# Cross-attention with a ternary feed-forward: sixteen batches written out, scores in plain float32, finer loads

## The chip, the cores and the metric

The kernel runs on one core of one Trainium2 chip. A core has five engines that run their own instruction streams and wait for each other on semaphores: TensorE (PE; its loads of the stationary operand are listed apart as PEld), VectorE (DVE), ScalarE (ACT), GpSimd (POOL) and SyncE (SP), which here issues every load and store of data. The metric is the device time of one execution in microseconds.

## The reference, cut to what matters

`x` is 16 batches of 112 rows of 256 numbers, `ctx` 16 batches of 375 rows of 256. All is float32.

```python
def _L0_xattn_ref(input_seq, condition_seq, Wq, bq, Wk, bk, Wv, bv):
    q = jnp.einsum('bsd,ed->bse', input_seq, Wq) + bq
    k = jnp.einsum('btd,ed->bte', condition_seq, Wk) + bk
    v = jnp.einsum('btd,ed->bte', condition_seq, Wv) + bv
    attn = jax.nn.softmax(jnp.einsum('bse,bte->bst', q, k), axis=-1)
    return jnp.einsum('bst,bte->bse', attn, v)

def _L0_ffn_ref(x, weight, gamma, beta):
    xn = layernorm(x) * gamma + beta
    scale = jnp.max(jnp.abs(xn)) / 127       # one maximum over all batches
    xq = jnp.round(xn / scale) * scale
    delta = 0.7 * jnp.mean(jnp.abs(weight))
    mask = jnp.abs(weight) > delta
    alpha = jnp.sum(jnp.abs(weight) * mask) / jnp.sum(mask)
    return jnp.einsum('bsi,oi->bso', xq, alpha * jnp.sign(weight) * mask)

x = x + _L0_xattn_ref(layernorm(x), ctx, Wq, bq, Wk, bk, Wv, bv)
return x + _L0_ffn_ref(layernorm(x), weight, gamma, beta)
```

The softmax is not scaled, and the one maximum over all batches stands between the attention and the last product.

## The kernel before, in words

**One batch.** The weights of query and key are first multiplied with each other (`qk`), so that the scores are a product of the projected, normalised `xn` with the raw context. The work on a batch is: normalise x on DVE (`xn`, with `rstd` by a power on POOL), transpose on PE, project (`ps_q_t`, L386, for two batches at once), multiply with the transposed context (`ps_scores`, L366), negative row maximum on DVE (`neg_max`), exponential on ACT (`probs`), three transposes (`ps_probs_t`, L354), product with the context (`ps_o_t`, L426), value product (`ps_att`, L399), residual on DVE (`x1`), second normalisation (`z`, L650, on DVE), transpose (`ps_z_t`, L417), gamma and beta on ACT (`y_t`), a running maximum on DVE.

**Split products.** Projection, scores and value product are made of operands split into a rounded part and a rest (type F32R, names ending in `_hi` and `_lo`): hi·hi, hi·lo, lo·hi, each over two halves of the 256 columns, six products where a plain one has two. So each batch of transposed context is first rounded by ACT (`ctx_t_hi`, L526) and the rest made by POOL (`ctx_t_lo`, L296), each over 128 x 750. The query gets the same by ACT (L539) and DVE (`q_t_lo`, L641). The context product is plain float32, and so is `qk` (L444).

**Order.** Each engine has its instructions in an order written by hand, by rounds (`tick`). PE's round t is: transposes of the probabilities of batch t, scores of t+1, in every second round the projection of two batches, value product of t-1, transposes of xn(t+4) and z(t-3), context product of t. Rounds 4 to 12 (to 10 on some engines) run in a loop of two rounds per pass (`Fori`), the others are written out.

**Loads.** SP issues all loads on one queue. `ctx_t_sb` (the transposed context) and `ctx_sb` have two buffers each. The load of the transposed context of batch b waits until POOL has made `ctx_t_lo` of b-2, the load of the context until the context product of b-2 is done. The query and key weights come in one transfer, x in four.

**Start and tail.** Ten products of a tile of ones (L433) stand first on PE, and eleven and six more in the tail. After the last batch comes the global maximum, its reciprocal (`act_inv`), the rounding of `y_t` in nine pieces shared by DVE, ACT and POOL, the last product (L515) piece by piece, and the last sum, seven pieces on DVE (L852) and two on POOL by way of ACT.

Of the kernel before, what the change touches and what calls it, by code (L numbers as in the profile page):

```python
# [13 lines left out]
P = 128  # L14
# [9 lines left out]
def cross_attention_then_ternary_ffn(nc, x, ctx, ctx_t, wqk, wvf, bv, out):  # L24
# [5 lines left out]
    assert SK == KT * TP and TP <= P and D == KD * P and SQ <= P  # L30
    ROWS = B * SQ
    W2 = KD * D
    PAIRS = B // 2

    ctx_rows = ctx.rearrange("b (p j) d -> b p (j d)", j=KT)

    with ExitStack() as stack:
# [9 lines left out]

        wqk_sb = sb("wqk_sb", [P, 2 * W2 + KD])
        wvf_sb = sb("wvf_sb", [P, 2 * W2 + 2 * KD])
        bv_all = sb("bv_all", [SQ, D])  # L50
        wq = wqk_sb[:, 0:W2].rearrange("p (k d) -> p k d", k=KD)
        wk = wqk_sb[:, W2:2 * W2].rearrange("p (k d) -> p k d", k=KD)
        bq = wqk_sb[:, 2 * W2:2 * W2 + KD]
        wv_t = wvf_sb[:, 0:W2]
        w_t = wvf_sb[:, W2:2 * W2]
        gamma = wvf_sb[:, 2 * W2:2 * W2 + KD]
        beta = wvf_sb[:, 2 * W2 + KD:2 * W2 + 2 * KD]
        ident = sb("ident", [P, P])
        ones = sb("ones", [P, P])
        minus_half = sb("minus_half", [SQ, 1])  # L60
        eps1, eps2 = sb("eps1", [SQ, 1]), sb("eps2", [SQ, 1])
        gamma_n = sb("gamma_n", [P, KD])


# [4 lines left out]

        x_sb = sb("x_sb", [SQ, B, D])  # L70
        x1_sb = sb("x1_sb", [SQ, B, D])
        y_t = sb("y_t", [P, KD, ROWS])
        ctx_t_sb = sb("ctx_t_sb", [P, 2, KD * SK])
        SKE = SK + SK % 2
        ctx_t_hi, ctx_t_lo = sb("ctx_t_hi", [P, 2, KD, SKE], F32R), sb("ctx_t_lo", [P, 2, KD, SKE], F32R)
        ctx_sb = sb("ctx_sb", [TP, 2, KT, D])


        xn = sb("xn", [SQ, 2, D])
        xn_t_hi, xn_t_lo = sb("xn_t_hi", [P, KD, 2, SQ], F32R), sb("xn_t_lo", [P, KD, 2, SQ], F32R)  # L80
        q_t_hi, q_t_lo = sb("q_t_hi", [P, KD, 2, SQ], F32R), sb("q_t_lo", [P, KD, 2, SQ], F32R)
        probs = sb("probs", [SQ, 2, SK])
        probs_t = sb("probs_t", [TP, 2, KT, SQ])
        o_t_hi, o_t_lo = sb("o_t_hi", [P, KD * SQ], F32R), sb("o_t_lo", [P, KD * SQ], F32R)
        xbv = sb("xbv", [SQ, 2, D])
        z = sb("z", [SQ, 2, D])
        stats1 = sb("stats1", [SQ, 2, 6])
        stats2 = sb("stats2", [SQ, 2, 6])
        mv1 = sb("mv1", [SQ, 2, 2])
        mv2 = sb("mv2", [SQ, 2, 2])  # L90
        ve1 = sb("ve1", [SQ, 2])
        ve2 = sb("ve2", [SQ, 2])
        rstd1 = sb("rstd1", [SQ, 2])
        rstd2 = sb("rstd2", [SQ, 2])
        neg_max = sb("neg_max", [SQ, 2])
        row_sum = sb("row_sum", [SQ, 2])
        inv_sum = sb("inv_sum", [SQ, 2])


        w_abs = sb("w_abs", [P, W2])  # L100
        w_sign = sb("w_sign", [P, W2])
        w_sum = sb("w_sum", [P, 1])
        w_delta = sb("w_delta", [P, 1])
        w_kept = sb("w_kept", [P, W2])
# [782 lines left out]
```

## Time and profile before

| | |
|---|---|
| median of three runs | 114.81 us (113.98 to 115.93) |
| span of the profiled execution | 114.2 us, taken as its own time |
| PE, PEld busy | 98.7 us (86%), 90.0 us (79%) |
| DVE, ACT, POOL busy | 89.5 us (78%), 62.2 us (54%), 67.9 us (59%) |
| moved | 17.23 MB, 151 GB/s in the mean |

The busy shares are means over stages with different limits, so the trace is read by stretches: the start until the first score product (0 to 12.9), the first two batches (to 31.7), the middle (to the end of the last context product, 96.3), the chain to the reciprocal of the global maximum and the last sums. Consecutive products on PE overlap in the records, so the price of a step there is the difference between its start and the next one's.

### The profile page before, as it was taken

How to read it: one execution, taken by the hardware profiler on the slowest of the kernel's cores; microseconds unless marked ns; L12 is line 12 of the kernel's file. 1: busy time of each engine (PE TensorE's matmuls, PEld its weight loads, DVE VectorE, ACT ScalarE, POOL GpSimd, SP SyncE). 2: the span in 40 equal slices, each digit the busy share in tenths (PEclk: the TensorE clock that was granted, in tenths of full speed). 3: DMA queues.
4: the chain of work that ended last, by engine and by line, in shares of the span. 5: the costliest groups of instructions: out<-in, count | busy, mean ns of one | idle time of the engine just before them, and what ended most of it. 6: DMA issues, size and time to landing. Idle time of an engine off the chain costs nothing.

```text
span 114.2 us, 2489 instructions
## 1 busy us (share of the span) xinstructions
PE 98.7 (86%) x713; PEld 90.0 (79%) x713; DVE 89.5 (78%) x237; ACT 62.2 (54%) x160; POOL 67.9 (59%) x116
## 2 busy tenths in 40 slices
PE   6886879619999999998998998998999999999940
PEld 6766579418999899897997997987989998878520
DVE  0447983618989999999999999999788878669830
ACT  4034675443418185783965868483885575427320
POOL 3222840825698594788688877959869543207440
PEclk9999999985599999999999999999999999999999
DMA  4999699554425354434535354464522230000785
GB/s 104 273 315 297 159 224 269 155 177 157 143 105 159 107 195 148 153 89 186 170 136 171 138 172 135 137 200 143 164 111 85 85 120 0 0 6 0 229 251 162
DMA packets 8600, 17.23 MB, mean 151 GB/s; under 512 B 592, under 2 KB 4288, under 8 KB 8592
## 3 DMA queue, kind: packets, MB, share of 16 engines
q1 hardware_dynamic: 8592, 17.13, 49.4%
q8 instruction: 4, 0.07, 0.2%
q14 instruction: 4, 0.03, 0.1%
HBM read 15.29 MB, written 1.84 MB: 150 GB/s over the span
## 4 chain that ended last, share of the span: by engine, by line
DVE 27%; PE 27%; issue 15%; DMA 15%; POOL 6%; ACT 3%; DVEq 2%; POOLq 1%; SPq 1%; ACTq 0%
PE ps_o_t L426 9%; DMA ctx_t_sb<-ctx_t 8%; DMA x_sb<-x 7%; PE ps_scores L366 4%; DVE z L650 4%; PE ps_att L399 4%; DVE q_t_lo L641 3%; DVE x_sb L761 3%; DVE stats L725 3%; DVE xn L657 2%; DVE stats L666 2%; DVE neg_max L687 2%; PE ps_scores L433 2%; PE ps_probs_t L354 2%; POOL rstd L322 2%
## 5 line engine op out<-in xcount | busy, mean ns | idle before, releaser
L296 POOL TENSOR_TENSOR ctx_t_lo<-ctx_t_sb,ctx_t_hi 128x750 fp32r<-128x750 f32 x15 | 24.8, 1650 | 5.4 <-ACT ctx_t_hi L526 5.4
L426 PE MATMUL ps_o_t<-probs_t,ctx_sb 125*128 125x112 f32 x192 | 25.5, 285 | 0.3 <-issue 0.3
L426 PEld LDWEIGHTS ps_o_t<-probs_t,ctx_sb 125*128 125x128 f32 x192 | 23.9, 200 | 0.7 <-issue 0.7
L526 ACT CAST ctx_t_hi<-ctx_t_sb 128x750 fp32r<-128x750 f32 x16 | 13.2, 826 | 7.5 <-DMA ctx_t_sb<-ctx_t 7.5
L650 DVE TENSOR_SCALAR z<-x_sb,mv,rstd 112x256 f32<-112x256 f32 (+1 forms) x16 | 15.2, 949 | 1.1 <-issue 1.0
L546 ACT ACTIVATE probs<-ps_scores,neg_max 112x375 f32<-112x375 f32 x16 | 9.2, 574 | 12.4 <-DVE neg_max L687 12.4
L553 ACT ACTIVATE y_t<-ps_z_t,wvf_sb,gamma_n 128x112 f32 (+1 forms) x31 | 12.3, 454 | 3.5 <-PE ps_z_t L417 2.7
L313 POOL TENSOR_TENSOR xbv<-x_sb,bv_all 112x256 f32<-112x256 f32 x16 | 13.3, 834 | 0.0
L657 DVE TENSOR_SCALAR xn<-x_sb,mv,rstd 112x256 f32<-112x256 f32 (+1 forms) x16 | 11.9, 743 | 1.3 <-POOL rstd L309 1.2
L307 POOL TENSOR_TENSOR ve<-mv,eps 112x1 f32<-112x1 f32 x16 | 3.6, 227 | 15.4 <-DVE mv L670 15.4
L539 ACT ACTIVATE q_t_hi<-ps_q_t,qk_b 128x224 fp32r<-128x224 f32 x15 | 5.9, 443 | 9.3 <-PE ps_q_t L386 9.3
L320 POOL TENSOR_TENSOR ve<-mv,eps 112x1 f32<-112x1 f32 x16 | 3.1, 194 | 12.5 <-DVE mv L729 12.5
L366 PE MATMUL ps_scores<-ctx_t_hi,q_t_hi 128*112 128x376 f32 x32 | 9.7, 386 | 0.5 <-ACT q_t_hi L539 0.5
L666 DVE BATCH_NORM_STATS2 stats<-x_sb 112x6 f32<-112x256 f32 (+1 forms) x16 | 6.7, 418 | 4.2 <-DMA x_sb<-x 4.2
L309 POOL TENSOR_TENSOR rstd<-ve,minus_half 112x1 f32<-112x1 f32 x16 | 9.2, 576 | 1.3
L322 POOL TENSOR_TENSOR rstd<-ve,minus_half 112x1 f32<-112x1 f32 x16 | 9.2, 575 | 1.3
L354 PE MATMUL ps_probs_t<-ident,probs 112*125 112x112 f32 x48 | 8.6, 289 | 1.6 <-ACT probs L546 1.6
L735 DVE TENSOR_TENSOR o_t_lo<-ps_o_t,o_t_hi 128x224 fp32r<-128x224 f32 x16 | 6.1, 379 | 4.8 <-ACT o_t_hi L561 4.5
L399 PE MATMUL ps_att<-wv_hi,o_t_hi 128*112 128x256 f32 x32 | 6.9, 298 | 2.7 <-ACT o_t_hi L561 2.6
L687 DVE TENSOR_REDUCE neg_max<-ps_scores 112x1 f32<-112x375 f32 x16 | 8.5, 534 | 0.6 <-PE ps_scores L366 0.5
L354 PEld LDWEIGHTS ps_probs_t<-ident,probs 112*125 112x125 f32 x48 | 6.8, 197 | 2.4 <-ACT probs L546 2.1
L366 PE MATMUL ps_scores<-ctx_t_lo,q_t_hi 128*112 128x376 f32 x32 | 8.3, 343 | 0.0
(142 smaller groups left out, 234.8 us busy)
## 6 DMA issues: line engine op xcount, KB each, us to landing
ctx_t_sb<-ctx_t SPq DMA_DIRECT2D x16, 375.0 KB, 4.8
ctx_sb<-ctx SPq DMA_DIRECT2D x16, 375.0 KB
out<-out_sb SPq DMA_DIRECT2D x7, 224.0 KB, 2.6
x_sb<-x SPq DMA_DIRECT2D x2, 448.0 KB, 10.3
x_sb<-x SPq DMA_DIRECT2D x1, 672.0 KB, 10.9
wvf_sb<-wvf SPq DMA_DIRECT2D x1, 514.0 KB, 11.1
wqk_sb<-wqk SPq DMA_DIRECT2D x1, 513.0 KB, 4.2
x_sb<-x SPq DMA_DIRECT2D x1, 224.0 KB, 2.7
```

The costliest lines, as they stand in the source:

```text
L296: nc.gpsimd.tensor_tensor(ctx_t_lo[:, par, :, 0:SK], ctx_t_sb[:, par, :].rearrange("p (k t) -> p k t", k=KD), ctx_t_hi[:, par, :, 0:SK].bi ...
L313: nc.gpsimd.tensor_tensor(xbv[:, par, :], xb(t), bv_all[:, :], ALU.add).then_inc(xbv_ready, 1)
L322: nc.gpsimd.tensor_tensor(rstd2[:, p:p + 1], ve2[:, p:p + 1], minus_half[:, :], ALU.pow).then_inc(rstd2_ready, 1)
L354: last = nc.tensor.transpose(ps_probs_t[0:TP, j * SQ:(j + 1) * SQ], probs[:, par, j * TP:(j + 1) * TP], ident[0:SQ, 0:SQ])
L366: last = nc.tensor.matmul(ps_scores[other][0:SQ, 0:SKE], q[:, k, other, :], c[:, other, k, :], start=(i == 0 and k == 0), stop=(i == 2 and ...
L399: last = nc.tensor.matmul(ps_att[0:SQ, 0:D], o[:, k * SQ:(k + 1) * SQ], w[:, k, :], start=(i == 0 and k == 0), stop=(i == 2 and k == KD - 1))
L426: last = nc.tensor.matmul(ps_o_t[:, m * SQ:(m + 1) * SQ], ctx_sb[:, par, j, m * P:(m + 1) * P], probs_t[:, par, j, :], start=(j == 0), sto ...
L526: nc.scalar.copy(ctx_t_hi[:, other, :, 0:SK], ctx_t_sb[:, other, :].rearrange("p (k t) -> p k t", k=KD))\
L553: last = nc.scalar.activation(y_cols(b, k), ps_z_t[:, k * SQ:(k + 1) * SQ], ACT.Identity, bias=beta[:, k:k + 1], scale=gamma_n[:, k:k + 1])
L650: nc.vector.tensor_scalar(z[:, par, :], x1b(b), mv2[:, par, 0:1], rstd2[:, par:par + 1], ALU.subtract, ALU.mult).then_inc(z_ready, 1)
L657: nc.vector.tensor_scalar(xn[:, other, :], xb(t + 5), mv1[:, other, 0:1], rstd1[:, other:other + 1], ALU.subtract, ALU.mult).then_inc(xn_r ...
L687: nc.vector.tensor_reduce(neg_max[:, other:other + 1], ps_scores[other][0:SQ, 0:SK], AX.X, ALU.max, negate=True).then_inc(neg_max_ready, 1)
```

## The change

All 16 batches are written out, without loops. The scores are two plain float32 products on the loaded context itself, so `ctx_t_hi`, `ctx_t_lo` and `q_t_lo` are gone. Five buffers hold transposed context, four the context, whose load is cut into 112 and 13 rows. The query and key weights come in four transfers, the value and feed-forward weights in two, x in seven, all in the order of use. Batches are projected in the groups of `GROUPS`: the first five plain (`PLAIN`), the last two, of four batches each, split as before. `z` goes to ACT, with a bias of minus mean times rstd that DVE makes (`shift`), except for batch 15. DVE adds the epsilons that POOL added. POOL keeps the powers, the sum of x and the value bias, and one split of the weights, and begins each round with a wait for `neg_max` of batch t+1. The last context product is copied and multiplied on by halves, all nine last sums are on DVE, and of the products of ones only five at the start stay.

```diff
+    GROUPS = [(0, 1), (1, 2), (2, 4), (4, 6), (6, 8), (8, 12), (12, 16)]
+    PLAIN = 5
+    RT, RC = 5, 4
+    X_PARTS = [(0, 1), (1, 2), (2, 4), (4, 6), (6, 8), (8, 12), (12, 16)]
+    Z_ON_DVE = 15
+    ROUND_BY = {"dve": (0, 2), "act": (1, 3, 4, 5, 6, 7, 8)}
...
-            def load_ctx_t(b, par):
-                at_least(sp, ctx_t_lo_ready, b - 1)
-                sp.dma_start(ctx_t_sb[:, par, :], of_batch(ctx_t, b)).then_inc(ctx_t_in[par], 16)
-
-            def load_ctx(b, par):
-                at_least(sp, o_t_in_psum, b - 1)
-                sp.dma_start(ctx_sb[:, par, :, :].rearrange("p j d -> p (j d)"), of_batch(ctx_rows, b)).then_inc(ctx_in[par], 16)
+            def load_ctx_t(b):
+                at_least(sp, scores_ready, b - RT + 1)
+                sp.dma_start(ctx_t_sb[:, b % RT, :], ctx_t[b]).then_inc(ctx_t_in[b % RT], 16)
+            def load_ctx(b):
+                at_least(sp, o_in_psum, b - RC + 1)
+                sp.dma_start(ctx_sb[0:TP16, b % RC, :], ctx_rows[b][0:TP16, :]).then_inc(ctx_in[b % RC], 16)
+                sp.dma_start(ctx_sb[TP16:TP, b % RC, :], ctx_rows[b][TP16:TP, :]).then_inc(ctx_in[b % RC], 16)
...
+            for t in range(1, B + 1):
+                pool.wait_ge(neg_max_ready, min(t + 2, B))
...
+                root_x1(t - 1)
...
+            def scores(b):
+                if b >= B:
+                    return
+                at_least(pe, probs_ready, b - 1)
+                pe.wait_ge(ctx_t_in[b % RT], 16 * (b // RT + 1))
+                g = group(b)
+                for k in range(KD):
+                    pe.wait_ge(q_ready[g], k + 1)
+                    last = nc.tensor.matmul(ps_sc[b % 2][0:SQ, 0:SK], q_t[:, g % 2, k, q_cols(b)],
+                                            ctx_t_sb[:, b % RT, k * SK:(k + 1) * SK], start=(k == 0), stop=(k == KD - 1))
+                last.then_inc(scores_ready, 1)
...
-            keep_warm(ps_z_t, 10)
+            keep_warm(ps_z, 5)
...
+            PROJECT_AT = {0: 2, 1: 3, 3: 4, 6: 5, 10: 6}
+            XN_AT = {2: 4, 4: 5, 5: 6, 7: 7, 9: 8}
+            for t in range(B):
+                transpose_probs(t)
+                if t == 1:
+                    attend(0)
+                    transpose_xn(3)
+                scores(t + 1)
+                if t > 1:
+                    attend(t - 1)
...
+                context_of(t)
...
+                if t < B - 1:
+                    transpose_z(t - 2)
...
```

**One round on PE, middle of the kernel.** `ps_scores` (now `ps_sc`) holds the scores, `ps_o_t` (`ps_o`) the context product, `ps_probs_t` (`ps_pt`) the transposed probabilities. Before:

```order
L354 MATMUL ps_probs_t<-ident,probs 125x112 [waits probs_t_ready,probs_ready]
L354 MATMUL ps_probs_t<-ident,probs 125x112 x2
L366 MATMUL ps_scores<-ctx_t_hi,q_t_hi 112x376 [waits q_t_hi_ready,probs_ready,ctx_t_lo_ready]
L366 MATMUL ps_scores<-ctx_t_hi,q_t_hi 112x376 [waits q_t_hi_ready]
L366 MATMUL ps_scores<-ctx_t_lo,q_t_hi 112x376 x2
L366 MATMUL ps_scores<-ctx_t_hi,q_t_lo 112x376 [waits q_t_lo_ready] x2
L399 MATMUL ps_att<-wv_hi,o_t_hi 112x256 [waits x1_ready,o_t_hi_ready]
```

And of the change:

```order
L358 MATMUL ps_pt<-ident,probs 125x112 [waits probs_t_ready,probs_ready]
L358 MATMUL ps_pt<-ident,probs 125x112 x2
L348 MATMUL ps_sc<-ctx_t_sb,q_t 112x375 [waits q_ready4,ctx_t_in1,probs_ready]
L348 MATMUL ps_sc<-ctx_t_sb,q_t 112x375 [waits q_ready4]
L391 MATMUL ps_att<-wv_hi,o_hi 112x256 [waits x1_ready,o_hi_ready]
```

Six score products have become two, and their wait for `ctx_t_lo` on POOL has become a wait for the load itself (`ctx_t_in1`). The order around them is the same.

**The start of SP's queue.** `wqk_sb` is the weights of query and key, `ctx_t_sb` transposed context. Before:

```order
L232 DMA x_sb<-x 112x2x256
L246 DMA wqk_sb<-wqk 128x1026
L232 DMA x_sb<-x 112x4x256
L239 DMA ctx_t_sb<-ctx_t 128x750 x2
L250 DMA wvf_sb<-wvf 128x1028
L243 DMA ctx_sb<-ctx 125x768
L232 DMA x_sb<-x 112x4x256
L239 DMA ctx_t_sb<-ctx_t 128x750 [waits ctx_t_lo_ready]
```

And of the change:

```order
L187 DMA x_sb<-x 112x256
L201 DMA wqk_sb<-wqk 128x258
L202 DMA wqk_sb<-wqk 128x256
L203 DMA wqk_sb<-wqk 128x256
L204 DMA wqk_sb<-wqk 128x256
L187 DMA x_sb<-x 112x256
L192 DMA ctx_t_sb<-ctx_t 128x750
L187 DMA x_sb<-x 112x2x256
L192 DMA ctx_t_sb<-ctx_t 128x750
L196 DMA ctx_sb<-ctx 112x768
L197 DMA ctx_sb<-ctx 13x768
```

The first wait on the queue stood at the eighth issue, the third load of transposed context; in the change no wait stands among the issues up to there.

**ACT at the first batches.** `o_t_hi` (now `o_hi`) is the rounded context product of batch 0, on which the value product waits. Before:

```order
L564 COPY probs_t<-ps_probs_t 125x336 [waits probs_t_in_psum]
L526 CAST ctx_t_hi<-ctx_t_sb 128x2x375 [waits scores_ready,ctx_t_in0]
L539 ACTIVATE q_t_hi<-ps_q_t,qk_b 128x224 [waits q_t_in_psum] x2
L546 ACTIVATE probs,row_sum<-ps_scores,neg_max 112x375 [waits neg_max_ready]
L532 CAST xn_t_hi<-ps_xn_t 128x2x112 [waits xn_t_in_psum]
L526 CAST ctx_t_hi<-ctx_t_sb 128x2x375 [waits scores_ready,ctx_t_in1]
L561 CAST o_t_hi<-ps_o_t 128x224 [waits o_t_in_psum]
```

And of the change:

```order
L561 COPY probs_t<-ps_pt 125x336 [waits probs_t_in_psum]
L532 COPY xn_t_f<-ps_xn 128x2x224 [waits xn_t_in_psum]
L553 ACTIVATE probs,row_sum<-ps_sc,neg_max 112x375 [waits neg_max_ready]
L612 CAST wv_hi<-wv_sb 128x512 [waits wv_in]
L568 CAST o_hi<-ps_o 128x224 [waits o_in_psum]
```

Two rounding copies that waited for loads of later batches have gone from ahead of the copy of batch 0; one that waits for the value weights stands there now.

## Rows read from the trace of the kernel before

**Rows 1.** Windows by stage: stretch, length, busy by engine (instructions), PEclk, DMA share, GB/s

```profile
0.00:12.90 12.90, 9.26 (x54) 8.30 (x55) 5.91 (x18) 4.90 (x10) 4.37 (x24) 1.00 0.83 237
12.90:31.70 18.80, 14.30 (x81) 12.91 (x82) 12.41 (x33) 9.21 (x25) 9.83 (x14) 0.82 0.67 183
31.70:96.30 64.60, 62.02 (x491) 58.94 (x490) 60.69 (x162) 41.80 (x114) 47.56 (x71) 1.00 0.42 137
```

**Rows 2.** Chain of waits, front: start us, length us, what

```profile
14.87 9.25 DMA ctx_t_sb<-ctx_t
...
27.62 2.56 PE ps_o_t L426 x12
```

**Rows 3.** Timeline of ACT and PE: start, length, instruction, idle before and releaser

```profile
24.14 0.82 ACT L526 CAST ctx_t_hi<-ctx_t_sb 128x750 fp32r<-128x750 f32 x1 [2.94 <-DMA ctx_t_sb<-ctx_t]
...
25.35 0.74 PE L399 MATMUL ps_att<-wv_hi,o_t_hi 128*112 128x256 f32 x2 [2.56 <-ACT o_t_hi L561]
```

**Rows 4.** Windows, one microsecond behind that idle stretch

```profile
27.00:28.00 1.00, 1.00 (x5) 1.00 (x6) 0.90 (x3) 0.58 (x3) 0.00 (x0) 0.50 0.40 135
```

**Rows 5.** Timeline of PE, two batches of the middle

```profile
52.00 0.48 PE L386 MATMUL ps_q_t<-xn_t_hi,qk_hi 128*128 128x224 f32 x2 [0.54 <-DVE xn_t_lo L634]
...
53.44 0.39 PE L399 MATMUL ps_att<-wv_hi,o_t_hi 128*112 128x256 f32 x2
...
54.14 0.35 PE L406 MATMUL ps_xn_t<-ident,xn 112*128 112x112 f32 x2
54.34 0.35 PE L417 MATMUL ps_z_t<-ident,z 112*128 112x112 f32 x2
54.53 1.50 PE L426 MATMUL ps_o_t<-probs_t,ctx_sb 125*128 125x112 f32 x12
55.87 0.49 PE L354 MATMUL ps_probs_t<-ident,probs 112*125 112x112 f32 x3
56.13 0.58 PE L366 MATMUL ps_scores<-ctx_t_hi,q_t_hi 128*112 128x376 f32 x2
...
57.23 0.40 PE L399 MATMUL ps_att<-wv_hi,o_t_hi 128*112 128x256 f32 x2
...
61.62 0.48 PE L386 MATMUL ps_q_t<-xn_t_hi,qk_hi 128*128 128x224 f32 x2 [0.46 <-DVE xn_t_lo L634]
```

**Rows 6.** Groups of the page: busy us, mean ns, idle before and releaser

```profile
L296 POOL TENSOR_TENSOR ctx_t_lo<-ctx_t_sb,ctx_t_hi 128x750 fp32r<-128x750 f32 x15 | 24.8, 1650 | 5.4 <-ACT ctx_t_hi L526 5.4
...
L526 ACT CAST ctx_t_hi<-ctx_t_sb 128x750 fp32r<-128x750 f32 x16 | 13.2, 826 | 7.5 <-DMA ctx_t_sb<-ctx_t 7.5
L650 DVE TENSOR_SCALAR z<-x_sb,mv,rstd 112x256 f32<-112x256 f32 (+1 forms) x16 | 15.2, 949 | 1.1 <-issue 1.0
L546 ACT ACTIVATE probs<-ps_scores,neg_max 112x375 f32<-112x375 f32 x16 | 9.2, 574 | 12.4 <-DVE neg_max L687 12.4
```

**Rows 7.** Product of the query weights: PE's timeline, then its group by form

```profile
5.93 1.04 PE L444 MATMUL ps_scores<-wqk_sb 128*128 128x256 f32 x4
...
L444 PE MATMUL ps_scores<-wqk_sb 128*128 128x256 f32 x8 | 2.1, 383 | 0.0
```

**Rows 8.** DMA issues: KB each, median us from issue to landing

```profile
wqk_sb<-wqk SPq DMA_DIRECT2D x1, 513.0 KB, 4.2
```

**Rows 9.** Timeline of the tail, DVE and ACT

```profile
96.36 0.34 ACT L561 CAST o_t_hi<-ps_o_t 128x224 fp32r<-128x224 f32 x1 [0.29 <-PE ps_o_t L426]
...
100.02 0.41 DVE L650 TENSOR_SCALAR z<-x_sb,mv,rstd 112x256 f32<-112x256 f32 x1 [0.72 <-issue]
...
103.23 0.16 DVE L838 RECIPROCAL act_inv<-act_scale 128x1 f32<-128x1 f32 x1
...
109.83 0.75 DVE L852 SCALAR_TENSOR_TENSOR out_sb<-ps_scores,out_scale,x_sb 112x512 f32<-112x512 f32 x1 [1.10 <-PE ps_scores L515]
```

**Rows 10.** Timeline of PE, products of ones at start and end

```profile
1.06 4.15 PE L433 MATMUL ps_z_t<-ones 128*128 128x128 f32 x20 [1.06 <-DVE ones L629]
...
102.38 1.50 PE L433 MATMUL ps_o_t<-ones 128*128 128x128 f32 x12
```

More of the change, by code:

```diff
@@ L70, in cross_attention_then_ternary_ffn @@
         x_sb = sb("x_sb", [SQ, B, D])
+        out_sb = x_sb
         x1_sb = sb("x1_sb", [SQ, B, D])
         y_t = sb("y_t", [P, KD, ROWS])
[L73 to L80, printed above, removed]
@@ L192, in after_piece @@
+        finished, ffn_in_psum, stored = sem("finished"), sem("ffn_in_psum"), sem("stored")
+        def at_least(eng, semaphore, n):
+            if n > 0:
+                eng.wait_ge(semaphore, n)
         def after_piece(semaphores, by, n):
-            name = next(e for e, pairs in by.items() if n in pairs)
+            name = next(e for e, pieces in by.items() if n in pieces)
             return semaphores[name], by[name].index(n) + 1
-        def have(b, lo, hi):
-            return not isinstance(b, int) or lo <= b <= hi
@@ L201, in ticks @@
-        def ticks(eng, first, loop_first, loop_last, last, tick):
-            for t in range(first, loop_first):
-                tick(t, t % 2)
-            with eng.Fori(loop_first // 2, loop_last // 2) as pair:
-                tick(2 * pair, 0)
-                tick(2 * pair + 1, 1)
-            for t in range(loop_last, last):
-                tick(t, t % 2)
-        def xb(b):
-            return x_sb[:, b, :] if isinstance(b, int) else x_sb[:, bass.ds(b, 1), :].rearrange("p o d -> p (o d)")
@@ new lines, in transpose_z @@
+            def transpose_z(b):
+                if not 0 <= b < B:
+                    return
+                pe.wait_ge(z_ready, b + 1)
+                u = next(n for n, (lo, hi) in enumerate(UNITS) if lo <= b < hi)
+                lo, hi = UNITS[u]
+                if b == 0:
+                    pe.wait_ge(q_ready[1], KD)
+                if b == lo:
+                    at_least(pe, y_ready, u)
+                for k in range(KD):
+                    to = ps_xn if b == B - 1 and k == 1 else ps_z
+                    at = (k * (hi - lo) + b - lo) * SQ
+                    last = nc.tensor.transpose(to[:, at:at + SQ], z[:, b % 2, k * P:(k + 1) * P], ident[0:SQ, 0:SQ])
+                last.then_inc(z_in_psum, 1)
@@ new lines, in normalise, with affine @@
+            def normalise(b):
+                if not 0 <= b < Z_ON_DVE:
+                    return
+                act.wait_ge(shift2_ready, b + 1)
+                at_least(act, z_in_psum, b - 1)
+                nc.scalar.activation(z[:, b % 2, :], x1_sb[:, b, :], ACT.Identity, bias=shift2[:, b:b + 1],
+                                     scale=rstd2[:, b:b + 1]).then_inc(z_ready, 1)
+            def affine(u):
+                lo, hi = UNITS[u]
+                act.wait_ge(z_in_psum, hi)
+                n = (hi - lo) * SQ
+                for k in range(KD if hi < B else 1):
+                    last = nc.scalar.activation(y_t[:, k, lo * SQ:hi * SQ], ps_z[:, k * n:(k + 1) * n], ACT.Identity,
+                                                bias=beta[:, k:k + 1], scale=gamma_n[:, k:k + 1])
+                last.then_inc(y_ready, 1)
```

1142 lines of the change are left out of this document (575 added, 567 removed).

## The prediction

> **What bounds the kernel now.** I read the stage windows first [rows 1]: PE, DVE and ACT busy and PEclk of three stretches. The long middle, 31.7 to 96.3 us, has PE busy 62.0 and DVE 60.7 of 64.6 us: both engines are nearly full. The stretch ahead of it, 12.9 to 31.7, has PE busy 14.3 of 18.8 at a mean granted clock of 0.82. So there are three targets: the front, the middle, and the tail behind 96.3, where little but one dependent chain runs.
>
> The front's loss has a cause in the chain of waits [rows 2]: one context load issued at 14.87 takes 9.25 us. The timeline shows who stood behind it [rows 3]: ScalarE waited 2.94 us for it in front of its rounding copy ctx_t_hi, the copy o_t_hi of batch 0 (L561) is queued behind that copy on the same engine, and PE idled 2.56 us for o_t_hi. After that idle stretch the clock column reads 0.50, the lower level of 1.2 GHz [rows 4], so the next steps run at half speed too. The second context product therefore ends only at 27.62 + 2.56 = 30.18 us [rows 2]. I call this moment A; E is the end of the last context product, 96.3 [rows 9].
>
> In the middle, two batches on PE [rows 5] give a price list by differences of starts: projection of two batches 1.44 (52.00 to 53.44), value product 0.70, transposes of xn 0.20 and of z 0.19, context product 1.34, transposes of probs 0.26, score product 1.10. One pair takes 9.62, and these sum to 1.44 + 2 x 3.79 = 9.02; 0.6 is lost, most of it the 0.46 wait for DVE's xn_t_lo in the last row. DVE is late because its own instructions are stretched: z takes 949 ns in the mean [rows 6], against 0.41 us for the undisturbed one in the tail [rows 9], while POOL is occupied 24.8 us by ctx_t_lo [rows 6].
>
> **The change, part by part.**
>
> *Scores in plain float32.* The passes ctx_t_hi (ScalarE, 13.2 us) and ctx_t_lo (POOL, 24.8 us) over each batch's context go [rows 6], and with them the wait of [rows 3]: a late context load can now hold PE only, not ScalarE's queue. Six reduced-precision products of 376 columns become two plain ones of 375, each recorded as two passes, as the context's six are (x12 in [rows 5]). No plain product of that width is in the trace. The nearest is that of the query weights [rows 7]: four passes of 256 columns in 1.04 us, each 0.38 long, so three steps in 0.66, 0.22 per pass. By columns that is 0.32 for 375, four of them 1.29 us: 0.19 more than 1.10. Bounds: below, the 1.10 of now; above, the 1.34 / 12 per 112 columns of the context product [rows 5], which gives 0.375 per pass and 1.50. I take 1.29, the row nearest in columns. It lies on PE's path for each batch.
>
> *Projection.* Batches 0 and 1 alone, then three pairs in plain float32: eight passes of 224 columns, 0.22 x 224 / 256 = 0.19 each, 1.54 against 1.44. The last eight batches go in two groups of four, 12 passes of 448 columns; passes of 224 cost 0.12 and of 376 0.183 [rows 5], so 448 some 0.213: 2.56 per group against 2 x 1.44. It nearly cancels.
>
> *DVE, ScalarE, POOL.* z leaves DVE for ScalarE, 0.95 each [rows 6], 13 us for the 14 batches of the middle; q_t_lo goes too and is not counted. Added are three one-column instructions per batch; the one-column reciprocal takes 0.16 [rows 9], so 14 x 3 x 0.16, 7. DVE falls from 60.7 to 55 or less in a middle that lasts over 60: no longer a bound. ScalarE gains 16 z; the 375-column exponential at 0.57 [rows 6] bounds one from above, 9 us in all against the 13.2 that leave, and it had 41.8 of 64.6 [rows 1]. z is taken two rounds later by PE, so a late one costs nothing until it is some 7 us late. POOL loses its longest instruction but gets a wait: each round begins with neg_max of the next batch, and the bias sum and the power for z are queued behind it. z waits for that power; its two rounds cover it, so I cost the wait at nothing. If the cover were gone, each round would pay the delay of the maximum itself.
>
> *Loads.* SP issues in order of use into five buffers of transposed context and four of context, so no issue waits before the sixth and the fifth load, and a buffer's release no longer hangs on POOL. Each context load becomes two issues (112 and 13 rows), 16 more on SP, whose queue does nothing else; a buffer is freed some three rounds before its data is used, which covers them. The weights go in four transfers of 128 KB instead of one of 513 that took 4.2 us [rows 8]; the first product on the one transfer began at 5.93 [rows 7]. The four carry the same bytes through the same engines, so I give the last piece 5.3, hardly a gain; ends 4.5 and 6.5.
>
> *The front, walked.* Last weights 5.3; products 1.0 [rows 7], copy, projection of batch 0 and bias 2.3 in all, an estimate (four steps of about half a us), 8.7 for the first score product against 12.9 now, where the second stretch of [rows 1] begins; score 1.3, maximum, exponential and transposes 1.6, 11.6; score of batch 1, transposes and context product 1.3 + 0.4 + 1.3, 14.6; projection of 2 and 3 1.5, probs 0.3, value product 0.7, transposes 0.4, score 1.3, projection of 4 and 5 1.5, context product 1.3: A at 21.7, say 22, against 30.2. Ends: 20 if nothing is late, 26 if each load is as late as now.
>
> *From A to E.* By [rows 5] 13 rounds of 0.26 + 1.29 + 0.70 + 0.19 + 1.34 = 3.78 are 49.1; the last without scores 2.3; five transposes of two xn 2.0; projections 1.54 + 2 x 2.56 = 6.7; weight sums 0.6, an estimate: 60.7 of pure PE. The same list for the kernel before (scores 1.10, six projections of 1.44) is 60.2, and it took 96.3 - 30.2 = 66.1, so 6 were lost to waits. With DVE and POOL relieved I give back more than half: 63, ends 60.7 (no wait) and 66.7 (the same loss). E = 22 + 63 = 85.
>
> *Tail.* Now, by the starts in [rows 9]: o_t_hi to z 3.7, z to act_inv's end 3.4, to the last DVE store product 7.2 (110.58), to the span's end 3.6, 17.9. The last context product is taken in halves and the variance's epsilon is added on DVE: 3.3. Twelve offset products stand before the last transposes on PE: 3.2, no more than 0.2 gained. DVE finishes all nine pieces alone: 0.75 for 512 columns [rows 9], the two of 256 taken at 0.45, 2 x 0.45 + 7 x 0.75 = 6.2; ahead of them it rounds 224 and 448 columns, by the same width 0.35 + 0.75, and a one-column product 0.16: 7.5. Last store 3.5. Sum 17.5, ends 17 and 19.5.
>
> *Clock.* Ten warm-up products become five, and the tail's eleven and six go. [...] The Trainium skill, page TensorE: Matmul & The Clock Gate, section on the clock gate, says that the throttled state is the default and activity releases it. [...] By it the front would be slower than walked, the sum 3 higher. I take the walked front: in the new order weights reach PE soon after its five warm-ups end, and stretches with PE half idle, as 9.3 of 12.9 busy [rows 1], did not lower the clock before.
>
> **Sum.** 22 + 63 + 17.5 = 102.5 against the profiled span of 114.2, whose own time I take as that span, nothing being shown around it. The median of the runs is 114.8, 0.6 above; carried over, **103**.
>
> **The rivals.**
> 1. *Loads don't land in the order of their issue.* All go through one queue and share the engines; a transfer ahead can be slow while a later one moves. For it: 9.25 us in [rows 2]. Against: it was issued at 14.87 only, since its buffer had to be released by POOL first; with five buffers it goes out some 9 us earlier. Price: A at 26 and the middle's waits for context 0.5: 106.5.
> 2. *The clock.* Front 3 more. In the tail the steps on PE (value product 0.7, transposes) double, 1.5; the nine pieces' 32 half-precision passes and the 16 of the offsets among them, given 0.20 each as in [rows 10], take 9.6 in place of the 7.5 of DVE: 2 more. 103 + 6.5 = 109.5.
> 3. *Slower: plain score passes don't overlap.* If a 375-column pass costs its full length, 0.38 x 375 / 256 = 0.56, a score product is 2.24, 0.95 more. 13 rounds give 12.4, projections 1.1, the front some 4.5: 121. It decides from about 0.9 per round on. Against it stand the context's 12 passes in 1.50 [rows 5] and the weights' four in 1.04, which do overlap.
>
> **Chances.** Forecast 0.72, with 99.5 to 106.5 as its own range (A 20 to 24, middle 61 to 65.5); loads 0.11; clock 0.13; no overlap 0.04. A measurement here tells some 2% from no change (112.5 to 117.1). Faster: forecast, loads and 0.09 of the clock, 0.92. Same: the clock's upper end, 0.04. Slower: 0.04. The range 99 to 108.5 takes in most of the forecast, nearly all of the loads' case and a part of the clock's, 0.8.
>
> **What the profile will show.** A first score product near 8.7 and the second context product ending near 22; score products starting to next step in 1.29; rounds of about 4.6 on PE with DVE under 90% busy in them; z on ScalarE under 0.6; E near 85; a tail of 17.5 with the clock column at 1.00. The forecast is wrong if PE waits for ctx_t_sb or ctx_sb past 22 us, if the clock column or the length of the early passes shows the lower level past 8 us, or if the rounds exceed 5 us, in which case an in-order wait on DVE or ScalarE, not PE's work, sets the pace.

## The result, and the profile after

| | before | changed |
|---|---|---|
| median of six runs each | 116.0 us (113.98 to 117.22) | 104.25 us (103.83 to 105.78) |
| ratio to before | | 0.910 (0.904 to 0.916) |
| profiled execution | span 114.2 | span 102.3, its own time 104.28 |

Ratios here and below compare undisturbed runs alone, and where a profiled execution was not one of these, the shortest span of its run is given beside its own. The prediction, 103 (99 to 108.5), holds the time. The spans fit more closely than the times (102.5 forecast, 102.3 measured): the profiled execution's own time is 2.0 above its span, where I had taken the two as equal and added 0.6 from a median.

The windows of the changed kernel, cut at the moments of the prediction (first score product, A, E, the reciprocal); columns as in [rows 1]:

```profile
0.00:11.10 11.10, 9.96 (x39) 8.41 (x39) 3.74 (x14) 2.54 (x6) 2.02 (x11) 1.00 0.82 219
11.10:24.60 13.50, 13.04 (x83) 11.10 (x83) 8.15 (x29) 6.58 (x18) 3.35 (x4) 1.00 1.06 284
24.60:85.60 61.00, 61.00 (x432) 53.16 (x430) 46.45 (x163) 38.96 (x98) 22.57 (x35) 1.00 0.54 149
85.60:92.20 6.60, 4.51 (x36) 3.82 (x34) 4.86 (x19) 2.99 (x7) 1.10 (x2) 1.00 0.02 5
92.20:102.30 10.10, 5.45 (x44) 4.61 (x44) 6.40 (x13) 4.48 (x7) 0.00 (x0) 1.00 0.60 182
```

From A to E, PE is busy for 61.00 of 61.00 us, against 62.0 of 64.6 in the middle of [rows 1]; DVE has 46.5, where it had 60.7. From the first score product to A the DMA share stands at 1.06: the engines that move data are as full as PE.

The chain of waits of the changed kernel in the middle (start, length, what) consists of PE alone:

```profile
46.18 1.23 PE ps_q L336 x6
47.41 1.22 PE ps_xn L336 x6
48.63 0.19 PE ps_z L422 x2
48.83 0.33 PE ps_pt L358 x3
49.15 1.26 PE ps_sc L348 x4
50.42 0.71 PE ps_att L391 x6
51.13 1.33 PE ps_o L373 x12
```

These answer to the price list of [rows 5]: a score product takes 1.26 (1.29 forecast, 1.10 before), a group of four batches is projected in 2.45 (2.56 forecast). The timeline of PE shows the front:

```profile
1.05 2.50 PE L297 MATMUL ps_z<-ones 128*128 128x128 f32 x10 [1.05 <-DVE ones L789]
3.65 0.98 PE L439 MATMUL ps_att<-wqk_sb 128*128 128x1 f32 x4
4.49 2.05 PE L446 MATMUL ps_sc<-wqk_sb 128*128 128x256 f32 x4
...
7.46 1.94 PE L446 MATMUL ps_sc<-wqk_sb 128*128 128x256 f32 x4
...
11.10 1.49 PE L348 MATMUL ps_sc<-ctx_t_sb,q_t 128*112 128x375 f32 x4
...
23.12 1.49 PE L373 MATMUL ps_o<-probs_t,ctx_sb 125*128 125x112 f32 x12
```

The weight products take 2.05 and 1.94 where [rows 7] had 1.04: PE runs at its lower level, 1.2 GHz, there, although the clock column reads 1.00. A is 23.12 + 1.49 = 24.6, against 30.2. The tail, by the timeline:

```profile
88.82 0.41 DVE L753 TENSOR_SCALAR z<-x_sb,mv,rstd 112x256 f32<-112x256 f32 x1 [0.20 <-POOL rstd L262]
...
92.08 0.16 DVE L873 RECIPROCAL act_inv<-act_scale 128x1 f32<-128x1 f32 x1
...
98.16 0.75 DVE L884 SCALAR_TENSOR_TENSOR x_sb<-ps_sc,out_scale,x_sb 112x512 f32<-112x512 f32 x1
```

From E (85.6): 3.2 to z, 3.4 to the end of the reciprocal, 6.7 to the end of the last sum, 3.4 to the end of the span, 16.7 in all against 17.9 in [rows 9].

### The profile page after: what moved, and what is told of

It reads as the page before. It is cut to its first block, busy times and chain, and to the rows that moved or that the text cites. A ratio compares the mean times of both kernels' runs of the same rounds, so it can differ in the third digit from the quotient of the medians.

```text
span 102.3 us, 1976 instructions
## 1 busy us (share of the span) xinstructions
PE 94.0 (92%) x626; PEld 81.1 (79%) x626; DVE 69.6 (68%) x233; ACT 55.6 (54%) x135; POOL 29.0 (28%) x52
## 4 chain that ended last, share of the span: by engine, by line
PE 90%; DVE 3%; ACT 2%; issue 1%; DVEq 0%
PE ps_o L373 20%; PE ps_sc L348 20%; PE ps_att L391 11%; PE ps_pt L358 6%; PE ps_sc L446 4%; PE ps_xn L311 3%; PE ps_q L325 3%; PE ps_z L422 3%; PE ps_z L297 2%; PE ps_q L336 2%; PE ps_xn L336 2%; PE ps_xn L325 2%; PE ps_att L439 2%; PE ps_sc L519 1%; PE ps_sc L429 1%; PE ps_att L404 1%
## 5 line engine op out<-in xcount | busy, mean ns | idle before, releaser
L373 PE MATMUL ps_o<-probs_t,ctx_sb 125*128 125x112 f32 x186 | 23.2, 274 | 0.0
L348 PE MATMUL ps_sc<-ctx_t_sb,q_t 128*112 128x375 f32 x64 | 22.9, 479 | 0.0
L373 PEld LDWEIGHTS ps_o<-probs_t,ctx_sb 125*128 125x128 f32 x186 | 22.3, 192 | 0.0
L256 POOL TENSOR_TENSOR x_sb<-x_sb,bv_all 112x256 f32<-112x256 f32 x16 | 11.6, 729 | 25.9 <-DVE neg_max L693 25.9
L262 POOL TENSOR_TENSOR rstd<-ve,minus_half 112x1 f32<-112x1 f32 x16 | 8.8, 549 | 18.7 <-DVE ve L737 18.7
L553 ACT ACTIVATE probs<-ps_sc,neg_max 112x375 f32<-112x375 f32 x16 | 9.2, 572 | 8.9 <-DVE neg_max L693 8.9
L348 PEld LDWEIGHTS ps_sc<-ctx_t_sb,q_t 128*112 128x112 f32 x64 | 10.1, 177 | 4.6 <-ACT q_t L546 0.4
L575 ACT ACTIVATE z<-x_sb,shift,rstd 112x256 f32<-112x256 f32 x15 | 9.1, 609 | 3.5 <-DVE shift L744 3.5
L391 PE MATMUL ps_att<-wv_hi,o_hi 128*112 128x256 f32 x30 | 9.9, 410 | 0.0
L655 DVE BATCH_NORM_STATS2 stats<-x_sb 112x6 f32<-112x256 f32 x16 | 6.3, 411 | 3.8 <-DMA x_sb<-x 3.8
L729 DVE BATCH_NORM_STATS2 stats<-x_sb 112x6 f32<-112x256 f32 x16 | 6.8, 427 | 0.5
```

The lines of the kernel that those rows point to most:

```text
L256: nc.gpsimd.tensor_tensor(x1_sb[:, b, :], x_sb[:, b, :], bv_all[:, :], ALU.add).then_inc(xbv_ready, 1)
L262: nc.gpsimd.tensor_tensor(rstd2[:, b:b + 1], ve2[:, b:b + 1], minus_half[:, 0:1], ALU.pow).then_inc(rstd2_ready, 1)
L348: last = nc.tensor.matmul(ps_sc[b % 2][0:SQ, 0:SK], q_t[:, g % 2, k, q_cols(b)], ctx_t_sb[:, b % RT, k * SK:(k + 1) * SK], start=(k == 0), ...
L373: last = nc.tensor.matmul(to, ctx_sb[:, b % RC, j * D + m * P:j * D + (m + 1) * P], probs_t[:, b % 2, j * SQ:(j + 1) * SQ], start=(j == 0) ...
L391: last = nc.tensor.matmul(ps_att[0:SQ, 0:D], o[:, b % 2, k * SQ:(k + 1) * SQ], w[:, k, :], start=(i == 0 and k == 0), stop=(i == 2 and k = ...
L553: nc.scalar.activation(probs[:, b % 2, :], ps_sc[b % 2][0:SQ, 0:SK], ACT.Exp, bias=neg_max[:, b:b + 1], accum_out=row_sum[:, b:b + 1]).the ...
```

## The experiments

The spans in the text are those of the profiled executions. The theory was the prediction's: the late load held the front (depth of buffers), and the passes of the split on POOL, by way of DVE, held the middle. The rivals are named with each run. The runs stand on three chips, and each ratio is to the kernel before on the same chip: one had two buffers, z on DVE, plain scores alone and ten products of ones; one had loops written out, deep buffers, plain scores two batches ahead and plain scores with deep buffers; one had the other four.

**Part by part, in the changed kernel: buffers, z.** Two buffers each:

```diff
-    RT, RC = 5, 4
+    RT, RC = 2, 2
```

> The changed kernel with two buffers each of transposed context and of context instead of five and four. Theory (depth of the loads freed the front): the loads of batches 2 and 3 are issued only when the scores of batches 0 and 1 are done, near 12.5 and 16, and at the present 6.5 us to landing they come at 19 and 22.5, about when they are used, while what is behind them in SP's queue comes later still: PE waits 1 to 3 us ahead of 30 us, span 103.5 to 105.5, and the middle keeps PE full. Rival (the end of the split freed the buffers early, depth is of no use): 102.3, within 0.5.

Span 102.9, ratio 0.907 (0.896 to 0.918). PE waits for no load, and of the 0.6 us 0.2 stand already at the first score product. The theory falls, the rival holds but for 0.1 us: in this order of loads two buffers do.

z back on DVE, for all batches but 14:

```diff
-                if not Z_ON_DVE <= b < B:
+                if not 0 <= b < B or b == B - 2:
```

> The changed kernel with z back on DVE for every batch but 14. Theory (POOL's long pass stretched z, and DVE now has 30% idle): z takes 0.41 us on DVE in place of 0.95, 14 of them 5.7 us more on DVE, less the 2.8 of the one-column shift; PE stays full and the span is 102.3, within 0.7. Rival (that z left DVE is what ended PE's waits): waits of PE for DVE come back, half of the 5 us that the middle won: 104.5 or more.

Span 102.9, ratio 0.899 (0.887 to 0.912); the first score product was 0.7 later, for reasons of the front, and the stretch from 25 to 86 has PE busy 61.0 of 61.0. The group of z:

```profile
L753 DVE TENSOR_SCALAR z<-x_sb,mv,rstd 112x256 f32<-112x256 f32 x15 | 6.2, 411 | 2.5 <-POOL rstd L262 2.5
```

0.41 us in place of the 0.95 of [rows 6]: that z left DVE brought nothing by itself, once POOL's pass is gone.

**POOL's pass put back**, with z on DVE as in the last run:

```diff
+                if t < B - 2:
+                    at_least(pool, extra_ready, t - 1)
+                    nc.gpsimd.tensor_tensor(extra_lo[:, :], extra[:, 0, :], extra[:, 1, :], ALU.subtract).then_inc(extra_ready, 1)
```

> The changed kernel with z on DVE, as in the run on that, and with POOL making an unused difference of 128 x 750 in each of its first 13 rounds, of the form and size of the old ctx_t_lo. Theory (POOL's pass stretches DVE's work on SBUF): z takes 0.8 to 1.2 us again in place of 0.41 and xn 0.6 or more, DVE's busy share rises by 8 to 12 us, and PE gets waits behind it: span 103.5 to 106. Rival 1: the stretch shows, but z's two rounds of slack hide it, span within 0.7 of the run without the pass (102.9). Rival 2: z is stretched by something else and stays at 0.41.

Span 113.6, ratio 1.013 (1.003 to 1.022): 10.7 more than without the pass, which undoes the whole gain. Its group of z, the largest of PE's waits (columns: waiter, released by, us in total, times, longest), and two rows of its timeline:

```profile
L760 DVE TENSOR_SCALAR z<-x_sb,mv,rstd 112x256 f32<-112x256 f32 x15 | 21.6, 1443 | 3.0 <-POOL rstd L265 2.9
```

```profile
PE ps_pt L365 <- ACT probs L560: 4.6, 9, 0.7
```

```profile
47.72 1.51 POOL L298 TENSOR_TENSOR extra_lo<-extra 128x750 fp32r<-128x750 f32 x1
47.79 1.59 DVE L760 TENSOR_SCALAR z<-x_sb,mv,rstd 112x256 f32<-112x256 f32 x1 [0.30 <-POOL rstd L265]
```

The pass ends at 49.23, z at 49.38: z is not slower, it stands still until the pass is over. The kernel before has the same picture, with ends at 50.13 and 50.28:

```profile
48.49 1.64 POOL L296 TENSOR_TENSOR ctx_t_lo<-ctx_t_sb,ctx_t_hi 128x750 fp32r<-128x750 f32 x1
48.81 1.47 DVE L650 TENSOR_SCALAR z<-x_sb,mv,rstd 112x256 f32 x1
```

The Trainium skill, page SBUF — State Buffer, section SBUF: two separate sides, says that a GpSimd instruction and a DVE instruction of certain kinds share a pair of ports under an exclusive lock: the one that starts first holds it for its whole instruction, and the other blocks. The trace agrees that z blocks, with 1.59 us in place of 0.41; that z is of such a kind is not in its rows. DVE's queue is in order, so neg_max, o_lo and xn stand behind z, and PE behind them, by way of the probabilities that ScalarE makes from neg_max: between 25 and 96 it is busy 64.5 of 71.0. That the pass held up POOL's own powers is not the cause: DVE's idle time for them ahead of z is 2.9 us against 2.5.

The theory had the way right and the size wrong, 103.5 to 106. Here 11 of the 13 passes fall on a z and xn keeps its 0.40; in the kernel before it falls on either (0.95 and 0.74 in the mean). So 10.7 us is the price of the pass at this place in the rounds, not what it cost the kernel before.

**Single parts, in the kernel before.** Loops written out, nothing else (the round of [rows 5] in a plain loop instead of `Fori`):

> The kernel before with its loops written out, nothing else. Theory: the loops cost nothing that PE waits for, 113.5 to 115.5. Rival (jumps of the loop cost): 1.5 to 3 us less.

Ratio 0.997 (0.988 to 1.007): the loops cost nothing that can be measured, and A is at 29.2. The same with deep buffers:

```diff
-                at_least(sp, ctx_t_lo_ready, b - 1)
+                at_least(sp, ctx_t_lo_ready, b - 4)
...
-                at_least(sp, o_t_in_psum, b - 1)
+                at_least(sp, o_t_in_psum, b - 3)
```

> The kernel before with loops written out and five and four buffers, split scores kept. Theory (the late load held the front, DVE stretched by POOL holds the middle): the second context product ends 3 to 5 us earlier than 30.2, the 66 us from there to the last one stay, span 109.5 to 111.5, and z still takes 0.9 us. Rival (the split's chain on ACT and POOL holds the front too): 113 to 115.

Span 112.7, ratio 0.991 (0.986 to 0.997); A at 29.7, not 3 to 5 us earlier, and z still takes 1.06. Its timeline, first SP, then ACT and PE:

```profile
6.27 3.66 SPq L244 DMA_DIRECT2D ctx_t_sb<-ctx_t  x1
```

```profile
23.65 0.82 ACT L531 CAST ctx_t_hi<-ctx_t_sb 128x750 fp32r<-128x750 f32 x1 [2.70 <-DMA ctx_t_sb<-ctx_t]
...
24.86 0.74 PE L404 MATMUL ps_att<-wv_hi,o_t_hi 128*112 128x256 f32 x2 [2.32 <-ACT o_t_hi L566]
...
26.91 2.77 PE L431 MATMUL ps_o_t<-probs_t,ctx_sb 125*128 125x112 f32 x12
```

The load that was issued at 14.87 in [rows 2] goes out at 6.27 here, and lands at 23.65 instead of 24.1. Not the buffer made it late, but the transfers themselves.

Plain scores alone, on two buffers:

```diff
-                at_least(sp, ctx_t_lo_ready, b - 1)
+                at_least(sp, scores_ready, b - 1)
...
-                    for i, (q, c) in enumerate(((q_t_hi, ctx_t_hi), (q_t_hi, ctx_t_lo), (q_t_lo, ctx_t_hi))):
+                        last = nc.tensor.matmul(ps_scores[other][0:SQ, 0:SK], q_t_hi[:, k, other, :],
+                                                ctx_t_sb[:, other, k * SK:(k + 1) * SK],
```

> The kernel before with one part of the change alone: scores as two plain float32 products on the loaded context, no ctx_t_hi, ctx_t_lo and q_t_lo; loops, two buffers, order and loads as before. Theory (the split's passes on POOL, ACT and DVE were what PE waited for): z on DVE falls from 0.95 towards 0.41, the middle loses its 6 us of waits and pays 16 x 0.16 = 2.6 for longer score products, the front gains 2 to 4: span 107 to 110 against 114.2. Rival (the new order and the deep loads carry the gain): the scores cost 2.6 and little comes back, 113 to 117.

Span 116.0, ratio 1.018 (1.003 to 1.034): slower, in the rival's range, and both theories missed why. The front first. SP's timeline, then PE's:

```profile
14.76 0.35 SPq L238 DMA_DIRECT2D ctx_t_sb<-ctx_t  x1
```

```profile
22.46 1.56 PE L409 MATMUL ps_o_t<-probs_t,ctx_sb 125*128 125x112 f32 x12 [1.89 <-issue]
...
30.23 1.88 PE L409 MATMUL ps_o_t<-probs_t,ctx_sb 125*128 125x112 f32 x12 [2.39 <-issue]
```

The load of [rows 2] goes out at the same moment as there, 14.76 against 14.87, and yet A is at 24.0 instead of 30.2: no rounding copy on ScalarE waits for that load any more. The loss lies behind A, and a wait of the DMA queue (columns as above) shows where it starts:

```profile
SPq L238 <- PE ps_scores L348: 62.5, 14, 8.5
```

With the split, a buffer of transposed context came free when POOL had made ctx_t_lo, a round and more ahead of the scores; now it comes free with the scores. SP issues in order, so the load of context behind the waiting one goes out late, and PE waits ahead of the context product (9.2 us in all, 1.9 of it before A). One batch less ahead unblocks the queue:

```diff
-        CTX_T_AHEAD = 3
+        CTX_T_AHEAD = 2
```

> The kernel before with plain scores, as in the run before it, and one edit more: transposed context is loaded two batches ahead instead of three, so that on SP's queue the context load of batch b+1 no longer stands behind a load that waits for the scores of b+1. Theory (the plain scores alone lost because that wait blocked the queue): PE's waits ahead of the context product go, some 9 us and the clock dips behind them, and what is left of the middle is PE's own work: span 104 to 107. Rival (two buffers that PE itself frees are too few in any order): waits of the same size stay, 112 to 116.

Span 108.1, ratio 0.950 (0.943 to 0.958), 1.1 above the theory's range: the waits of the middle are gone, as the theory said (from 30 us to E, at 90.15, PE is busy 59.60 of 60.15), one of 1.8 us in the front is left. PE's row for it, which puts A at 25.0, and DVE's group of z:

```profile
22.53 2.50 PE L408 MATMUL ps_o_t<-probs_t,ctx_sb 125*128 125x112 f32 x12 [1.82 <-issue]
```

```profile
L612 DVE TENSOR_SCALAR z<-x_sb,mv,rstd 112x256 f32<-112x256 f32 (+1 forms) x16 | 7.7, 479 | 0.7 <-issue 0.7
```

With the split gone, z takes 0.48 in place of the 0.95 of [rows 6], in the kernel before and on the same engine. With deep buffers in place of that edit (five and four, written out, old order of loads):

> The kernel before with plain scores, loops written out and five buffers of transposed context and four of context; order of rounds and of loads as before. Theory (split and blocked queue were all that PE waited for): span 103.5 to 106.5, the middle at PE's own pace, about 61 us from the second to the last context product; what is left to the changed kernel is its front and tail. Rival (the new order of the rounds is needed too): waits of PE of 3 us or more stay in the middle, 108 or more.

Span 110.8, shortest 108.7, ratio 0.950 (0.939 to 0.961), no better than two: the rival's time, but not its reason. PE's waits stand ahead of 32 us (A is at 25.2), and from 37 on PE is busy 55.8 of 55.9:

```profile
19.91 1.52 PE L353 MATMUL ps_scores<-ctx_t_sb,q_t_hi 128*112 128x375 f32 x4 [1.67 <-DMA ctx_t_sb<-ctx_t]
...
31.66 2.57 PE L414 MATMUL ps_o_t<-probs_t,ctx_sb 125*128 125x112 f32 x12 [2.60 <-issue]
```

Behind the 2.60 the same 12 passes take 2.57 instead of 1.49, the lower level again. So the loads were left to test.

**The loads, in the changed kernel.** Each context load whole:

```diff
-                sp.dma_start(ctx_sb[0:TP16, b % RC, :], ctx_rows[b][0:TP16, :]).then_inc(ctx_in[b % RC], 16)
-                sp.dma_start(ctx_sb[TP16:TP, b % RC, :], ctx_rows[b][TP16:TP, :]).then_inc(ctx_in[b % RC], 16)
+                sp.dma_start(ctx_sb[:, b % RC, :], ctx_rows[b]).then_inc(ctx_in[b % RC], 16)
```

> The changed kernel with each context load as one transfer of 125 rows instead of 112 and 13. Theory (in the run with deep buffers on the old kernel the share of busy DMA engines fell to 0.5 to 0.8 while loads were late and SP's issues took up to 4.8 us, so transfers of 125 rows fill only some of the engines and hold up what is queued behind them): DMA share in the first 25 us falls from 1.0 to below 0.9, PE waits for context and transposed context, the second context product ends at 26 to 30 instead of 24.6, span 104.5 to 108. Rival (the prediction's: the cut in two changes nothing): 102.3, within 0.7.

Span 112.5, shortest 108.9; ratio 0.966 (0.957 to 0.975). Both lie above the theory's 104.5 to 108. The windows of the changed kernel, then of this run, then a row of this run's SP and two of its PE:

```profile
10.00:25.00 15.00, 14.54 (x92) 12.41 (x93) 9.49 (x33) 7.41 (x21) 3.72 (x5) 1.00 1.07 286
```

```profile
10.00:25.00 15.00, 14.04 (x88) 11.64 (x88) 8.08 (x26) 7.16 (x20) 3.18 (x4) 1.00 0.79 197
25.00:40.00 15.00, 11.66 (x74) 9.58 (x72) 8.30 (x34) 8.12 (x21) 5.14 (x8) 0.98 0.71 177
```

```profile
12.73 4.07 SPq L192 DMA_DIRECT2D ctx_t_sb<-ctx_t  x1
```

```profile
23.46 1.49 PE L372 MATMUL ps_o<-probs_t,ctx_sb 125*128 125x112 f32 x12
...
38.54 1.91 PE L347 MATMUL ps_sc<-ctx_t_sb,q_t 128*112 128x375 f32 x4 [1.89 <-issue]
```

In the same 15 us 197 GB/s move with a part of the engines idle, in place of 286 with all of them; an issue on SP takes 4.07 us where the same one takes 0.35 in the changed kernel, and PE waits. It waits past A: A itself is at 25.0, not at the 26 to 30 of the theory, and 5.7 us of waits ahead of context and score products follow it in the profiled execution. The Trainium skill, page DMA: Bandwidth & Descriptors, section on why a DMA increments its semaphore by 16, says that a transfer uses the largest number of engines up to 16 that divides the sizes of its slowest dimension on both sides, here its rows: that makes 5 for 125 rows, 16 for 112 and 13 for 13. The trace agrees as far as the share goes, 0.79 against 1.07; engine by engine it wasn't read.

The order of the loads of the kernel before, all other things as changed (x(n) and ctx_t(n) stand for `load_x(n)` and `load_ctx_t(n)`):

```
x(1) x(2) x(3) ctx_t(0) ctx_t(1) wv wf ctx(0) x(4) x(5) ctx_t(2) bv ctx(1) ctx_t(3) x(6) ctx_t(4) ctx(2) ...
```

> The changed kernel with its loads issued in the order of the kernel before (x and all other weights ahead of context), buffers and the cut in 112 and 13 rows kept. Theory (order of use): the transposed context of batch 2 lands behind 3.7 MB instead of 2.4, at 280 GB/s some 4.5 us later, near 17, and context of batch 1 and transposed context of batch 3 near 19: just ahead of their use at 20.3 and 23.1, so PE waits at most 1 us, span 102.3 to 103.5. Rival (the order is what freed the front): 105 or more.

Span 106.8, shortest 105.0, without an interval. The wait came one batch later than I had looked for it, at the context product of batch 2:

```profile
22.88 1.49 PE L373 MATMUL ps_o<-probs_t,ctx_sb 125*128 125x112 f32 x12
...
29.28 2.54 PE L373 MATMUL ps_o<-probs_t,ctx_sb 125*128 125x112 f32 x12 [2.61 <-issue]
```

A is 24.4, no later than in the changed kernel, and 2.61 us of wait and the slow passes behind it make the loss: between 25 and 40 us the mean granted clock is 0.89. The rival's 105 or more is met, by the shortest span only just, and not by way of A.

**The clock in the front.** Ten products of ones at the start:

```diff
-            keep_warm(ps_z, 5)
+            keep_warm(ps_z, 10)
```

> The changed kernel with ten products of ones at the start in place of five. Theory (clock): the weight products run at the lower level there (four passes in 2.05 and 1.94 us, against 1.04 in the kernel before, which had ten), so ten bring them to about 1.0 each: the first score product starts near 9.6 instead of 11.10, the span falls by about 1.5, to 100.8. Rival (loads): the weights' pieces set the front; the longer warm-up only delays, the first score product starts at 11.1 or later and the span is 102.3 to 103.

Span 102.1, shortest 100.6; ratio 0.887 (0.874 to 0.901). Its timeline of PE:

```profile
5.48 0.85 PE L439 MATMUL ps_att<-wqk_sb 128*128 128x1 f32 x4
6.19 1.43 PE L446 MATMUL ps_sc<-wqk_sb 128*128 128x256 f32 x4
...
8.05 1.04 PE L446 MATMUL ps_sc<-wqk_sb 128*128 128x256 f32 x4
...
10.55 1.49 PE L348 MATMUL ps_sc<-ctx_t_sb,q_t 128*112 128x375 f32 x4
```

The second product gains as the theory said, the first in part; but the five more products of ones cost the 1.8 us by which the first one-column product starts later, so 0.55 is left at the first score product. Eight of ones, and the one-column products moved behind both halves of the weight product (ScalarE's copy of them goes behind that of the product):

```diff
+            for k in (1, 0):
+                for m in range(KD):
+                    last = nc.tensor.matmul(ps_att[:, m:m + 1], wk_sb[:, k, m * P:(m + 1) * P], bq_sb[:, k:k + 1],
+                                            start=(k == 1 and m == 0), stop=(k == 0), skip_group_check=True)
+            last.then_inc(qk_b_in_psum, 1)
             project(0, 0)
```

> The changed kernel with eight products of ones at the start, and the eight one-column products for the query's bias moved from ahead of each half of the weight product to behind both, where PE waits for the copies of the product. Theory (clock and 1.2 us of one-column products on the path hold the front): the first weight product starts at 4.8, the second is at the upper level (four passes in 1.04), the first score product starts at 9.6 to 10.0 instead of 11.10, span 100.5 to 101.2. Rival (loads or the copies hold it): the first score product stays at 10.5 or later, span 101.7 or more.

Median 102.46, span 100.9, ratio 0.893 (0.888 to 0.898): the interval lies below that of the changed kernel, though the two were not measured side by side. Its timeline of PE:

```profile
4.44 1.03 PE L442 MATMUL ps_sc<-wqk_sb 128*128 128x256 f32 x4
...
5.50 1.07 PE L442 MATMUL ps_sc<-wqk_sb 128*128 128x256 f32 x4
6.41 0.95 PE L448 MATMUL ps_att<-wqk_sb 128*128 128x1 f32 x8
...
8.85 1.52 PE L348 MATMUL ps_sc<-ctx_t_sb,q_t 128*112 128x375 f32 x4 [0.18 <-DMA ctx_t_sb<-ctx_t]
...
21.22 1.49 PE L373 MATMUL ps_o<-probs_t,ctx_sb 125*128 125x112 f32 x12
```

Both weight products run at the upper level, the first score product starts 2.25 us earlier than in the changed kernel, A is 22.7, and now a load is what PE waits for at 8.85.

## Why the prediction was right, and where it was not

- *Front, A at 22, measured 24.6.* The step that failed is the clock's, "I take the walked front". The weight products took 2.05 and 1.94 instead of 1.0, the second until 9.4 us: the prediction's own sign of being wrong, the lower level past 8 us. The first score product started at 11.10 instead of 8.7; from there to A it is 13.5 us against 13.3 walked. Its argument from [rows 1] did not carry: there ten products of ones had been followed by weight products of 1.04, here five are followed by one of 2.05. The sentence of the Trainium skill, page TensorE: Matmul & The Clock Gate, section on the clock gate, that the throttled state is the default, had been given 3 us in the front and set aside; 2.4 were measured. The trace agrees that PE starts at the lower level: ten passes of ones take 2.50 us at the start here, twelve took 1.50 at the end in [rows 10]. With the lower level and the one-column products both off the path (the last run) the walk holds: 8.85 and 22.7. The weight products make up 1.9 of those 2.25 us.
- *Why the front got faster.* The prediction credited the buffers and the end of ScalarE's wait. The buffers bring nothing to A in either kernel: 29.7 with deep ones and the split, 24.8 with two in the changed kernel. The end of the split brings it: with plain scores alone, on the loads, the order and the buffers of before, A is at 24.0, and at 25.0 and 25.2 in the two runs built on it. What shows as its way is ScalarE's wait, as predicted; how much the split's other passes have in it was not separated. The new loads hardly move A (25.0 with whole context loads, 24.4 in the old order), and the first score product, held back by the early clock, starts hardly sooner than with plain scores alone (11.10 against 11.25).
- *What was costed at nothing.* The cut of the context load in 112 and 13 rows was priced as 16 more issues, the order of the loads not at all. Both keep PE from waiting past A: the span is 108.9 at the shortest without the cut, 105.0 in the old order, 102.3 with both. My argument against the first rival, that a load issued 9 us earlier would land earlier, is refuted for the loads of the kernel before: issued 8.6 earlier, it landed 0.5 earlier.
- *Middle, 63, measured 61.0.* The mechanism held, with a size too cautious: 60.7 of pure PE was forecast, and PE waits for nothing between A and E. Of the 6 us that the prediction calls lost to waits in the kernel before, PE stood idle for 2.6 (busy 63.5 of 66.1); the rest is in longer steps. That POOL's pass makes DVE late is shown both ways, z falling to 0.48 without it in the kernel before and rising to 1.44 with it in the changed one; that plain scores cost 0.16 per batch and no more is in the chain. Of the two things that relieve DVE, the end of the pass counts and z's move does not, as long as the pass is gone. Whether z on ScalarE would have been enough with the pass kept was not tried. On ScalarE z takes 0.61, over the 0.57 that was to bound it, and nothing waits for it before E.
- *Plain scores alone* is slower, which the prediction did not see: it named no price for the queue when a buffer comes free later.
- *Tail, 17.5, measured 16.7*: nine pieces on DVE ended 0.8 sooner than summed. The clock held in the tail, so the half of the second rival that stood there did not come.
- *Third rival*: passes overlap, 1.26 for a score product.

The sum came out at 102.5 against 102.3 because 2.6 too little in the front met 2 too much in the middle and 0.8 too much in the tail. That the total was better than its parts is luck.

## What to carry to other kernels

Before a transfer is called hidden, see how many rows it has and what share of the engines it keeps busy: here loads of 125 rows slowed everything queued behind them. When a load comes late, ask which engine's queue stands behind it: the late load of [rows 2] cost nothing more once ScalarE had no copy waiting for it. When a change alters what frees a buffer, walk the queue that waits for it in order; the loss of a correct simplification can sit there. And where DVE is slow beside GpSimd, look at whose instruction ends first, not at DVE's own length.

## What the runs showed of the hardware

- A z of 0.41 us beside a POOL pass over 128 x 750 lasts until 0.15 us behind the pass's end (1.59 us), yet neg_max, which reads PSUM, kept its mean of 0.54 (0.537 in that run, 0.544 in the changed kernel).
- An issue on SP's queue takes 0.3 to 0.7 us in the changed kernel up to 30 us, and up to 5.9 in the run with the same depth of buffers whose context loads have 125 rows.
- Four passes of the weight product took 1.03 us directly behind eight products of ones, 1.43 behind ten with 0.85 us of one-column products between, 2.05 behind five with 0.98 us of them between; one execution of each is profiled. The column of the granted clock read 1.00 in all three; only the durations show the level.
